# A decoder layer on one core: self attention in steps of one sequence and 16 heads, with tokens and weights for the query projection left on chip

**Profile.** One profiled execution on the slowest core, in us unless ns is written; L12 is line 12 of the kernel. 1 busy time (PEld: TensorE's weight loads), 2 busy tenths in 40 slices (PEclk: granted clock), 3 DMA queues, 4 the chain that ended last, 5 costly groups with the idle time before them and its releaser, 6 DMA issues. The chain is left out here.

```text
span 3007.1 us, 52915 instructions
## 1 busy us (share of the span) xinstructions
PE 2844.3 (95%) x16796; PEld 2596.4 (86%) x16796; DVE 2146.2 (71%) x2655; ACT 1714.4 (57%) x2641; POOL 1579.4 (53%) x1154
## 2 busy tenths in 40 slices
PE   7996989999999999999999999999999999987999
PEld 6775989998989898989999998989898989985877
DVE  4552236888878888888788888878787888883344
ACT  2332345766666666666666766666666666662321
POOL 0002232757574757575675757574757575653230
PEclk9997999999999999999999999999999999997999
DMA  1015661222222222121222222222222131114621
GB/s 61 27 34 182 241 216 38 50 54 48 48 48 48 50 52 60 36 76 41 54 47 52 54 51 47 48 48 48 48 53 58 38 76 38 36 22 136 205 75 49
DMA packets 296441, 202.56 MB, mean 67 GB/s; under 512 B 226700, under 2 KB 266108, under 8 KB 295052
## 3 DMA queue, kind: packets, MB, share of 16 engines
q1 hardware_dynamic: 281216, 163.71, 21.0%
q10 hardware_dynamic: 14172, 32.51, 3.0%
q0 software_dynamic: 816, 3.19, 0.3%
HBM read 145.25 MB, written 50.97 MB: 65 GB/s over the span
## 5 line engine op out<-in xcount | busy, mean ns | idle before, releaser
L953 POOL TENSOR_TENSOR ca_keysum<-ca_keysum,ca_weights 128x448 f32<-128x448 f32 (+1 forms) x704 | 1056.8, 1501 | 60.0 <-POOL ca_keysum L953 0.4
L995 ACT ACTIVATE ca_weights<-ca_bank 128x448 f32<-128x448 f32 (+1 forms) x832 | 449.3, 540 | 301.4 <-PE ca_bank L88 211.3
L1124 DVE TENSOR_TENSOR ca_weights_lo<-ca_weights,ca_weights_hi 128x896 fp32r<-128x896 f32 x384 | 567.4, 1488 | 32.9 <-ACT ca_weights_hi L1013 32.0
L1092 DVE TENSOR_TENSOR ca_keymax<-ca_bank,ca_keymax 128x448 f32<-128x448 f32 (+1 forms) x704 | 437.4, 621 | 129.7 <-ACT ca_weights L995 109.3
L1103 DVE TENSOR_TENSOR ca_weights<-ca_weights,ca_max_wide 128x1792 f32<-128x1792 f32 (+1 forms) x256 | 419.2, 1658 | 77.8 <-PE ca_max_wide L1272 77.8
L950 POOL TENSOR_TENSOR ca_keysum<-ca_weights 128x448 f32<-128x448 f32 x64 | 74.3, 1161 | 755.2 <-ACT ca_weights L1001 753.5
L86 PE MATMUL ca_bank<-split_w_hi,split_ctx_hi 128*128 128x256 f32 x1536 | 440.9, 287 | 3.5 <-DVE ca_keymax L1092 1.1
L88 PE MATMUL ca_bank<-split_w_hi,split_ctx_lo 128*128 128x256 f32 x1536 | 431.3, 281 | 0.0
L87 PE MATMUL ca_bank<-split_w_lo,split_ctx_hi 128*128 128x256 f32 x1536 | 430.1, 280 | 0.0
L1013 ACT ACTIVATE ca_weights_hi<-ca_weights 128x896 fp32r<-128x896 f32 x384 | 364.3, 949 | 73.4 <-PE ca_out L88 58.0
L86 PE MATMUL ca_bank<-split_ctx_hi,split_w_hi 128*128 128x384 f32 (+1 forms) x1024 | 354.8, 347 | 9.5 <-DMA ca_ident<-ident 7.7
(11 more groups left out here) (177 smaller groups left out, 5447.2 us busy)
## 6 DMA issues: line engine op xcount, KB each, us to landing
split_ctx_raw<-ctx SPq DMA_DIRECT2D x45, 768.0 KB, 5.0
q<-qp_q_stage_hi ACTq DMA_DIRECT2D x32, 448.0 KB, 2.5
q<-qp_q_stage_lo ACTq DMA_DIRECT2D x32, 448.0 KB, 2.6
ca_q_hi<-q SPq DMA_DIRECT2D x64, 224.0 KB, 3.3
ca_q_lo<-q SPq DMA_DIRECT2D x64, 224.0 KB, 3.7
ca_inv_wide<-inv SPq DMA_DIRECT2D x64, 224.0 KB, 3.6
oT<-ca_out_stage SPq DMA_DIRECT2D x64, 224.0 KB, 2.8
oe_o_raw<-oT SPq DMA_DIRECT2D x32, 448.0 KB, 3.6
```

Source lines behind the costliest of these rows:

```text
L953: nc.gpsimd.tensor_tensor(su[0:w], su[0:w], pr[0:w, c], ALU.add).then_inc(sum_ok, 1)
L995: nc.scalar.activation(pr[0:w, c], bank[0:w, c % NBANK, 0:NQ], ACT.Copy).then_inc(s_out, 1)
L1092: nc.vector.tensor_tensor(mx[0:w], bank[0:w, c % NBANK, 0:NQ], pr[0:w, 0] if c == 1 else mx[0:w], ALU.max).then_inc(max_ok, 1)
L1124: nc.vector.tensor_tensor(ptl[:, s], pr[:, c:c + 2], pth[:, s].bitcast(F32), ALU.subtract).then_inc(lo_ok, 1)
```

**Old kernel.**

| | before |
|---|---|
| time, median of 3 runs | 3004.88 us (3004.42 to 3006.98) |
| the profiled execution's own time | 3008.91 us |
| its span in the trace | 3007.1 us |
| TensorE (PE) busy | 2844.3 us, 95% |
| VectorE (DVE) busy | 2146.2 us, 71% |
| ScalarE (ACT) busy | 1714.4 us, 57% |
| GpSimd (POOL) busy | 1579.4 us, 53% |
| mean granted clock of TensorE | 0.985 |

**Reference program.**

```python
x = x + self_attn(layernorm(x))    # 32 heads of 16, one shared key/value head, causal, softmax
x = x + cross_attn(layernorm(x), ctx)   # ctx 16 x 1500 x 512; 32 heads of 128, 4 key/value heads
x = x + experts(layernorm(x))      # 64 rank-16 experts, top 16

def self_attn(x):
    q = (x @ wq.T + bq).reshape(b, t, 32, 16)
    k = (x @ wk.T + bk).reshape(b, t, 16);  v = (x @ wv.T + bv).reshape(b, t, 16)
    scores = einsum('bqhd,bkd->bhqk', q, k) / 4      # masked with -inf above the diagonal
    attn = einsum('bhqk,bkd->bqhd', softmax(scores), v)
    return attn.reshape(b, t, 512) @ wo.T + bo

def cross_attn(x, ctx):
    q = x @ Wq           # 512 -> 32 heads of 128: the query projection
    ...
```

**Modification.** A step of self attention is now one sequence and 16 heads: the transposed queries of two chunks of eight heads stand as 2 x 56 rows, the keys of one sequence as 8 heads x 56 columns, so a unit has four steps for eight. The tokens are copied out twice side by side, so that the values come out on both halves of the partitions, and are multiplied by a row mask into a block-diagonal tile of two heads (36 columns). The loop is written out, the order of the engines' work in a unit is new, and the first loads are waited for in three groups. A new class holds the split tokens and the weights of the first two heads across the first two stages: ScalarE and GpSimd fill them during self attention, and the second stage neither loads nor splits them. The tokens are still written to DRAM for the cross attention. The diff is cut to its core.

```diff
+class Early:
...
+    def __init__(self, m):
+        self.xh = m.sb("xn_hi", [P, DC, NTOK], F32R)
+        self.xl = m.sb("xn_lo", [P, DC, NTOK], F32R)
+        self.wr = m.sb("w_raw", [P, 2, DC, P])
+        self.wh = m.sb("w_hi", [P, 2, DC, P], F32R)
+        self.wl = m.sb("w_lo", [P, 2, DC, P], F32R)
+        self.w_in = [m.sem(f"w_in{k}") for k in range(2)]
+        self.w_hi, self.w_lo = m.sem("w_hi"), m.sem("w_lo")
...
-            for dst, src in ((idn, ident), (msk, mask), (hmask, headmask), (wqkv, w_qkv), (bq, b_q),
-                             (bk, b_k), (bv, b_v), (bo, b_o), (wo, w_o)):
-                sp.dma_start(dst[:], src).then_inc(loaded, 16)
...
+            sp.dma_start(idn[:], ident).then_inc(id_in, 16)
+            for dst, src in ((wqkv, w_qkv), (bq, b_q), (bk, b_k), (hmask, headmask), (msk, mask)):
+                sp.dma_start(dst[:], src).then_inc(early_in, 16)
+            for dst, src in ((vrow, v_rows), (vbias, v_bias), (vx, v_ones), (bo, b_o), (wo, w_o)):
+                sp.dma_start(dst[:], src).then_inc(late_in, 16)
+
+            def tokens(u):
+                sp.wait_ge(xn_ok, u)
+                sp.dma_start(xt[:], x[u * PAIR:(u + 1) * PAIR]).then_inc(x_in, 16)
+
+            tokens(1)
+            tokens(2)
+            for k in range(2):
+                sp.dma_start(early.wr[:, k], w_q[k]).then_inc(early.w_in[k], 16)
+            for u in range(NPAIR):
+                at_least(sp, bias_ok, u)
+                sp.dma_start(xr[:], x[u * PAIR:(u + 1) * PAIR]).then_inc(r_in, 16)
+                if u + 3 < NPAIR:
+                    tokens(u + 3)
+                sp.wait_ge(x1_ok, u + 1)
+                sp.dma_start(x1[u * PAIR:(u + 1) * PAIR], x1t[:]).then_inc(x1_out, 16)
+            sp.wait_ge(x1_out, 16 * NPAIR)
+            sp.wait_ge(x2T_out, 16 * NPAIR)
+            sp.wait_ge(x2l_ok, NPAIR)
+            sp.wait_ge(early.w_lo, 2)
...
+            def low_tokens(u):
+
+                pool.wait_ge(x2T_ok, u + 1)
+                pool.wait_ge(x2h_ok, u + 1)
+                s = slice(u * PAIR, (u + 1) * PAIR)
+                nc.gpsimd.tensor_tensor(early.xl[:, :, s], x2T[:], early.xh[:, :, s].bitcast(F32), ALU.subtract).then_inc(x2l_ok, 1)
+
+            def low_head(k):
+                pool.wait_ge(early.w_hi, k + 1)
+                nc.gpsimd.tensor_tensor(early.wl[:, k], early.wr[:, k], early.wh[:, k].bitcast(F32), ALU.subtract).then_inc(early.w_lo, 1)
+
...
+            pool.wait_ge(late_in, 16 * 5)
+            for u in range(NPAIR):
+                if u + 2 < NPAIR:
+                    reciprocal_std(u + 2, meanvar, vareps, rstd_ok)
+                if u >= 1:
+                    low_tokens(u - 1)
+                bias(u)
+                reciprocal_std(u, meanvar2, vareps2, rstd2_ok)
+                if u in (3, 4):
+                    low_head(u - 3)
+            low_tokens(NPAIR - 1)
...
+            def copy_xnT(u):
+                act.wait_ge(xnT_ps, u + 1)
+                nc.scalar.activation(xnT[:].rearrange("p c s n t -> p (c s) n t"),
+                                     m0[:, 0:4 * PAIR].rearrange("p (c t) -> p c t", t=T).unsqueeze(2).broadcast_to([P, 2 * DC, 2, T]),
+                                     ACT.Copy).then_inc(xnT_ok, 1)
+
+            def store_xn2T(u):
+                act.wait_ge(x2T_ps, u + 1)
+                nc.scalar.activation(early.xh[:, :, u * PAIR:(u + 1) * PAIR], m0[:, 0:4 * PAIR].rearrange("p (c t) -> p c t", c=DC),
+                                     ACT.Copy).then_inc(x2h_ok, 1)
+                at_least(act, x2T_out, 16 * u)
+                at_least(act, x2l_ok, u)
+                nc.scalar.activation(x2T[:].rearrange("p c t -> p (c t)"), m0[:, 0:4 * PAIR], ACT.Copy).then_inc(x2T_ok, 1)
+                act.wait_ge(x2T_ok, u + 1)
+                act.dma_start(xn2T[:, :, u * PAIR:(u + 1) * PAIR], x2T[:]).then_inc(x2T_out, 16)
...
+                    if s == 1 and u >= 1:
+                        copy_attnT(u - 1)
+                    if s == 2 and u + 1 < NPAIR:
+                        copy_xnT(u + 1)
+                    if s == NS and u >= 1:
+                        store_xn2T(u - 1)
+                    if s == 3 and u in (3, 4):
+                        act.wait_ge(early.w_in[u - 3], 16)
+                        nc.scalar.activation(early.wh[:, u - 3], early.wr[:, u - 3], ACT.Copy).then_inc(early.w_hi, 1)
...
+            def keys_values(u):
+                dve.wait_ge(kv_ps, u + 1)
+                for s in range(2):
+                    nc.vector.scalar_tensor_tensor(kbd[:, s], kps[:, s * T:(s + 1) * T].unsqueeze(1).broadcast_to([P, HPC, T]),
+                                                   bk[:, 0:1], hmask[:].unsqueeze(2).broadcast_to([P, HPC, T]),
+                                                   ALU.add, ALU.mult).then_inc(k_ok, 1)
-                    o = ob[0:PAIR, h, 0:16 * VX].rearrange("p (h v) -> p h v", h=16)
+                    nc.vector.scalar_tensor_tensor(vx[:, u % 2, :, h, 0:HD1], vps, vrow[:, h:h + 1],
+                                                   vbias[:, h].unsqueeze(1).broadcast_to([PAIR, 2, HD1]),
+                                                   ALU.mult, ALU.add).then_inc(v_ok, 1)
...
+            start_norm(0)
+            normalize(0)
+            start_norm(1)
+            normalize(1)
+            dve.wait_ge(early_in, 16 * 5)
+            dve.wait_ge(late_in, 16 * 5)
+            keys_values(0)
+            queries(0, 0)
+            for u in range(NPAIR):
...
+                        queries(u, 1)
+                        if 1 <= u and u + 1 < NPAIR:
+                            start_norm(u + 1)
...
+                        if u >= 1:
+                            divide(u - 1)
+                    if s == 1 and 1 <= u and u + 1 < NPAIR:
+                        normalize(u + 1)
+                    if s == 2 and u >= 1:
+                        residual(u - 1)
+                    if s == 3 and u >= 1:
+                        normalize_x1(u - 1)
+                if u + 1 < NPAIR:
+                    keys_values(u + 1)
+                    queries(u + 1, 0)
...
+            def scores(u, s):
+                cp, seq = s // 2, s % 2
+                pe.wait_ge(qT_ok, 2 * u + cp + 1)
+                pe.wait_ge(k_ok, 2 * u + seq + 1)
+                at_least(pe, shift_ok, u * NS + s - 1)
+                out = sc[0:PAIR, s % 2, 0:HPC * T]
+                nc.tensor.matmul(out, qT[:, cp, seq].rearrange("p c t -> p (c t)"), kbd[:, seq].rearrange("p h k -> p (h k)"),
+                                 start=True, stop=False)
+                nc.tensor.matmul(out, idn_r[:], msk_r[:], start=False, stop=True).then_inc(s_ps, 1)
+            def turn(u, s):
+                pe.wait_ge(exp_ok, u * NS + s + 1)
+                at_least(pe, pT_ok, u * NS + s - 1)
+                rows = pe_[:, s % 2].rearrange("p (g h) k -> p g (h k)", h=2)
+                for g in range(4):
+                    last = nc.tensor.transpose(tp[0:PAIR, s % 2, g * PAIR:(g + 1) * PAIR], rows[:, g], idn[0:PAIR, 0:PAIR])
+                last.then_inc(pT_ps, 1)
...
+                for g in range(4):
+                    o = ((s % 2) * HPC + 2 * g) * VX
+                    last = nc.tensor.matmul(ob[0:PAIR, s // 2, o:o + 2 * VX], pT[:, s % 2, g],
+                                            vx[:, u % 2, s % 2].rearrange("p h v -> p (h v)"), start=True, stop=True)
+                last.then_inc(o_ps, 1)
...
+            blanks(pe, 44, m.sem("pe_blanks"))
+            pe.wait_ge(id_in, 16)
+            turn_x(0)
+            pe.wait_ge(early_in, 16 * 5)
+            project_kv(0)
+            project_q(0, 0)
+            pe.wait_ge(rounded, 2)
+            scores(0, 0)
+            project_q(0, 1)
+            scores(0, 1)
+            pe.wait_ge(late_in, 16 * 5)
+            for u in range(NPAIR):
+                turn(u, 0)
+                scores(u, 2)
+                if u >= 1:
+                    turn_attn(u - 1)
+                turn(u, 1)
+                scores(u, 3)
+                weighted(u, 0)
+                if u >= 1:
+                    project_out(u - 1)
+                if u + 1 < NPAIR:
+                    turn_x(u + 1)
+                turn(u, 2)
+                weighted(u, 1)
+                if u + 1 < NPAIR:
+                    project_kv(u + 1)
+                turn(u, 3)
+                weighted(u, 2)
+                if u + 1 < NPAIR:
+                    at_least(pe, x1_ok, u)
+                    project_q(u + 1, 0)
+                if u >= 1:
+                    turn_xn2(u - 1)
+                if u + 1 < NPAIR:
+                    scores(u + 1, 0)
+                    project_q(u + 1, 1)
+                weighted(u, 3)
+                if u + 1 < NPAIR:
+                    scores(u + 1, 1)
...
         HALF = NTOK // 2
         NP = H2 // 2
         LOOP = NP - 6
-        raw = m.sb("xn_raw", [P, DC, NTOK])
-        xh = m.sb("xn_hi", [P, DC, NTOK], F32R)
```

(156 more changed lines are left out.)

241 lines of the change are left out of this document (69 added, 172 removed).

**Outcome.** New time over old: 0.9737, so faster.

| | before | after |
|---|---|---|
| time, median (4 runs each, same chip) | 3005.93 us (3004.42 to 3010.11) | 2927.26 us (2925.48 to 2929.51) |
| ratio | | 0.9737 (95%: 0.972 to 0.9753) |
| profiled execution, its span | 3008.91, 3007.1 us | 2926.87, 2925.1 us |
| TensorE busy | 2844.3 us, 95% | 2786.4 us, 95% |
| VectorE, ScalarE, GpSimd busy | 2146.2, 1714.4, 1579.4 us | 2107.8, 1683.4, 1585.9 us |

The change takes 78.7 us off by the medians, 82.0 us by the two spans. The stretch from 90 to 120 us, the tile of the stored tokens and the timeline of the changed kernel answer to the earlier trace rows.

What follows compares the result with a forecast made beforehand. TensorE was taken to bound self attention. Savings of 57 us (units), 6 us (start) and 14 us (end) sum to 77 us, from 3005.93 us before; forecast 2928 us, between 2912 and 2946.

Steps and rivals of the forecast that it cites:

- the units of self attention: Self attention: a unit goes from 27.4 to 20.3 us; eight units give 57 us.
- The main cause: Self attention: TensorE sets the pace, busy 28.8 of 30 us; what it is spared should come off the time.
- The unit of before: Self attention before the change: output stores 164.6 us apart over six units, taken as 27.4 us each.
- One step spared: Self attention: a head step of weight turn, scores and weighted sum costs 2.2 us; four fewer per unit save 8.8 us.
- The values' extra projections: Self attention: each sequence's values projected by themselves, eight more small matmuls, adding some 0.9 us a unit.
- The waits: Ahead of a unit's second turn: TensorE waits for VectorE's work in one piece, 0.8 us more a unit.
- The start: Start of self attention: fewer loads awaited, half the queries needed; first scores 6 us before the present 25.62 us.
- The end: End of self attention: tokens and two heads' weights already split; projection some 5 us after last tokens, 14 us less.
- The feared way to slower: Self attention: waits drop TensorE to 1.2 GHz, units cost up to 40 us, kernel near 3085 us; slower 0.03.
- The later stages just move forward: Stages after self attention: they only move forward, with no term of their own in the 77 us sum.

**Why the prediction was right, and which terms were off.**

The forecast was 2928 us, with three terms: 57 us from the units of self attention, 6 us at its start, 14 us at its end. Measured are 2927.26 us; by the trace the stretch of the units gave 60.0 us, the start 7.1 us, the end 14.6 us, 81.7 us in all until the query projection begins. That the median lies within 1 us of the forecast is partly luck: the forecast's sum is 77 us, the trace's 4.7 us more, and the medians' gain, 78.7 us, lies between.

**The main cause** is the one that was named. TensorE sets the pace of self attention, busy 27.18 of 28.36 us per unit of two sequences, and half of each score step was spent on keys of the other sequence, which the mask shut out. Steps of one sequence and 16 heads need four passes of turn (the transposes of the weights), scores and weighted sum for eight. A unit takes 20.41 us for 28.36, and this with the same full clock. When 6.3 us of matmuls per unit were put back, the unit grew by 10.4 us: the added work and some 4.6 us of half clock, less 0.4 us of a wait that it filled. TensorE has next to no room to hide work in. With the new steps but the old boundary the kernel took 0.978 of before, with both 0.9737: some four fifths of the gain are the steps and the start, 14 us are the boundary.

**The unit of before was mis-sized.** The prediction took 27.4 us, the average of six units between two stores of tokens. The last of these stores lies in a unit in which no new sequences enter, and which is therefore shorter. Between equal places of two full units it is 28.36 us. The gain of 7.1 us a unit does not hang on this, as it was added up from its own terms; the 20.3 us foreseen for the new unit does, and that it lies so near the 20.41 us measured is luck. So is the product: eight times 7.1 us is 57 us, eight times the measured 7.95 us would be 64 us, and the stretch gave 60.0 us, as the last unit saved only 3.3 us.

**One step spared** was put at 2.2 us, with the weighted sum at its printed duration of 0.87 us. Records of matmuls overlap; from the start of the sum to the start of what follows it is 0.71 us, and a step 2.05 us. Four of them are 8.2 us, not 8.8.

**The values' extra projections** were put at 0.9 us. The projections of keys and values together took 1.68 us from start to start before and take 2.49 us, 0.8 us more. (They are four matmuls more, of two records each, and not eight; the 0.9 us had been read from eight records.)

**The waits went the other way.** The prediction added 0.8 us a unit for TensorE waiting on VectorE's longer piece of work ahead of the second turn. That wait is there (0.68 us of idle time, 0.8 us start to start, and 0.2 us more ahead of the first scores), but the unit of before had two like it:

```profile
137.17 0.59 PE L456 MATMUL sa_transposed<-sa_ident,sa_weights 112*112 112x112 f32 x4 [0.41 <-ACT sa_weights L278]
...
139.50 0.59 PE L456 MATMUL sa_transposed<-sa_ident,sa_weights 112*112 112x112 f32 x4 [0.78 <-ACT sa_weights L278]
```

Start to start these two cost 1.6 us, for 1.0 us now, so the waits fell by 0.55 us. Measured terms: -8.2 + 0.8 - 0.55 = -7.95 us, which is the 7.95 us of the unit. The errors of the predicted 7.1 us (step too large, waits with the wrong sign) partly cancelled, so the total came out closer than its terms.

**The start** was put at 6 us and is 7.1 us. When TensorE waited again for all the loads, with the code behind it in the same place, the first scores came at 25.3 us, as before, and the projection 6.7 us later. The split waits are the cause of this term: TensorE's first matmul begins at 14.33 us before, at 7.68 us in the changed kernel and at 14.29 us with the one wait. From it to the first scores it is 11.3, 10.9 and 11.0 us, so that only half of the queries are projected ahead of the scores brings no more than 0.4 us. In the kernel's time the term shows as 0.17%, with overlapping intervals, and with the one wait and the code moved by one instruction the kernel took no longer at all (0.9736 of before).

**The end** was put at 14 us, with the projection 5 us behind the last tokens; it began 4.6 us behind them. With the tokens read back and split as before, the projection began 15.8 us later and the span ended 14.0 us later; the units did not change (20.43 us). So the work that ScalarE and GpSimd took over in the units is free, and so is the 1.6 us by which it slows VectorE.

**The feared way to slower** was a fall of TensorE's clock. It did not come, as the clock was 1.00 in all full units. It is near, though. With 3.5 us of VectorE work per unit put back, TensorE's idle time in a unit rose by only 0.4 us, but the granted clock was 0.50 for 6.8 us of each unit, and the unit grew by 3.5 us, of which the low clock was 2.8 us and the wait 0.7 us. The fear had the wrong size and cause: not half clock throughout, and not long waits, but a stretch of half clock in each unit. It began there right behind the value products, in a wait of 0.54 us; with matmuls put back it began in the last of these products, with no wait ahead of it for 12.5 us. What makes the clock fall stays open.

**"The later stages just move forward"** holds for this pair of traces: 2732.7 and 2732.4 us from the projection to the end. It is not certain beforehand. In the kernel that waits for all its loads at once, one empty instruction fewer at the head of TensorE's program moved cross attention from 2190.7 to 2197.2 us. What of the 3 us between the medians' gain (78.7 us) and the spans' (82.0 us) is scatter and what is not stays open; the runs of one kernel lie up to 5.7 us apart.

The loop's new form is next to no part of the gain: the old loop, written out, brought 0.7 us up to the projection. That kernel took 6.6 us less than before; 3.8 us of it lay behind the start of the projection, where the changed kernel gained nothing.

**What to carry to other kernels.**

Count the useful columns of a masked step before anything else: a block that the mask shuts out costs as much as a useful one (the score matmuls of a tile half masked out and of one fully used took 0.92 us alike), and here it could be filled with more heads of the same sequence. Size a pipelined stage between equal places of two full units, and its parts from start to start, not by first and last stores or printed durations. Before reading a difference of some us as the effect of an edit, look whether the stages behind it kept their length; an edit that adds an instruction can move code and pay or cost as much as what is being measured.

**What the runs showed of the hardware.**

**The clock does not follow the busy share of the profile.** With matmuls put back, TensorE was busy without a break for 12.5 us at full clock, and then, still without a break, the granted clock fell to 0.50 for 10.2 us; it did so in four units in a row. The changed kernel, busy 19.6 of 20.4 us a unit with one wait of 0.68 us, kept 1.00. At 0.50 the 16 records of the query projection took 3.73 us, at full clock 2.02 us; these are the levels of 1.2 and 2.4 GHz. The Trainium skill, in "TensorE: Matmul & The Clock Gate", section "What's actually happening", has a monitor that sets the clock between these two levels by how busy the array has been. The two levels agree with these traces; taken as the profile's busy share, the rule does not, by the fall behind 12.5 us of unbroken work. What made the clock fall was not tried.

**The place of code in TensorE's program costs time.** In cross attention, 13 weighted products, each behind idle time of kind issue, waited 13.0 us in all in the changed kernel. Between two kernels that wait for all their loads at once, they waited 12.5 us, and 6.1 us with one instruction more ahead of everything, with 6.5 us less for the stage. The Trainium skill, in "Advanced Engine Details and Errata", section "ISA Cache", gives TensorE a cache of 128 KB for its instructions, in lines of 16 KB. A loop that crosses from one line into another would fit the two sums, but no run here shows the lines.

**VectorE slows down beside GpSimd.** The same normalization of 112x512 took 0.54 us in one unit and 1.33 us in the next, where GpSimd split the weights at that moment:

```profile
90.75 0.54 DVE L380 TENSOR_SCALAR sa_xn<-sa_x,sa_meanvar,sa_rstd 112x512 f32<-112x512 f32 x1
...
110.93 1.27 POOL L253 TENSOR_TENSOR early_w_lo<-early_w_raw,early_w_hi 128x512 fp32r<-128x512 f32 x1
...
111.15 1.33 DVE L380 TENSOR_SCALAR sa_xn<-sa_x,sa_meanvar,sa_rstd 112x512 f32<-112x512 f32 x1
```

It falls where TensorE has work, and both units last 20.41 us. The other normalization of a unit takes 1.35 to 1.37 us in five units, also beside an operation of GpSimd. In the kernel without the early split all 16 normalizations took 0.54 or 0.55 us, and VectorE was busy 11.36 us a unit for 12.95; so it is what GpSimd does beside them that slows them. What in GpSimd's operation does it was not tried.
